# Placing the heads' query rows: by DMA transfers, or spread by TensorE and copied by ScalarE and VectorE

## Chip, cores and metric

The kernel runs on the 8 cores of one Trainium2 chip. Each core computes one half of the query rows of one of four sequences; the cores don't talk to each other. The metric is the device time in microseconds (us) of the slowest core. An execution's time is a little longer than its longest span, which the profile counts from a core's first to its last instruction.

## What is computed

The input is x of shape (4, 1024, 128). Two residual blocks follow each other:

```python
x = x + linear_attn(layernorm(x))   # q, k = exp(-0.5*(h@W + b)**2); per head sum(q*k) * (h@Wv + bv); @ Wo + bo
x = x + ffn(layernorm(x))
# ffn, per sequence of 1024 positions, 16 heads of 8 columns:
h = layernorm(x, ln1);  q, k, v = h@wq, h@wk, h@wv
y = x' + softmax(causal(q k^T) / sqrt(8)) v @ wo + bo
h = layernorm(y, ln2);  top 2 of 8 experts by h@gate_w, softmax of the two scores as weights
out = y + sum_e weight_e * (silu(h@w1[e]) * (h@w2[e])) @ w3[e]
```

All of it is float32. Where the kernel uses the one-pass format (`F32R`), it splits a number into a head (the rounded value) and a rest (what the rounding left), and multiplies the parts.

## The kernel before

**Tiling.** A core handles one sequence's 1024 key positions in `NC = 4` chunks of 256 (`W`), of which 128 per chunk (`WQ`) are its own query positions. The 16 heads are 4 groups (`NG`) of 4 heads (`HG`).

**Order.** No engine's order is written by hand. `work_order()` is a list planner: each unit of work has an engine, a duration, a lag and the units it waits for, and the planner lays the units out in time, each engine in the order of their planned starts. The program then issues each engine's units in that order, so an engine that waits for one unit holds all behind it. Where the plan of TensorE has a gap, up to the first `exponents` unit, it puts in `filler` matmuls, whose result nobody reads and which keep the clock up. They write to PSUM bank 7.

**First part (the head of the program).** After 8 warm-up matmuls (L1093), each chunk goes through a long dependent chain: layernorm statistics on VectorE, `turn` (L1111, transpose), `turned` (ScalarE, L959), `forms` (L1120, L1121), `values` (L1127), `squares` (ScalarE, L965 and L966), `square_sum` (VectorE, L695), `features` (ScalarE, L978), `coeff` (L1133), `mix` (VectorE, L702), `mix_out` (L1140), `x1` (VectorE, L708), the second statistics (L663 to L723, with the power on GpSimd, L591), `x1_normal` (VectorE, L732), `turn1` (L1149), `turned1` (ScalarE, L984), and then the projections `q` (L1160), `k` (L1167) and `v` (L1174). The four chunks overlap on five engines.

**Query rows.** The scores are matmuls over 128 rows in which each head has its own 32 rows (`qop`, zero elsewhere) and each of a head's 8 columns takes 4 rows: parts of the number, and one row for the row's maximum. `q` makes all parts at once, with a weight in which each column stands three times (4 matmuls, one bank, `bQ`). `q_heads` (ScalarE, L990) writes signed heads, `q_rests` (VectorE, L740) the rests, into `qparts`. Then `q_rows` moves them to their places in `qop`, with four DMA issues per chunk on ScalarE's own queue:

```python
for i in range(HG):
    rows = slice(ROWS * i, ROWS * (i + 1))
    a.dma_start(qop[rows, :, i % SHARE, c * WQ:(c + 1) * WQ], qparts[rows, :, :])
```

In the planner `q_rows` costs ScalarE 0.3 us a chunk and lands 3.3 us later. The keys are split by `k_heads` (ScalarE, L995) and `k_rests` (VectorE, L746) and moved by `k_rows`, three transfers a chunk on SyncE's queue (L521). `q_rests` of a chunk waits until the chunk before has landed.

**Second part.** 96 `scores` matmuls (L1200) feed 96 `maximum` units (VectorE, L767). The maxima of a group become rows: `max_spread` (ScalarE, L1020), `turn_max` (L1220), `max_heads` (ScalarE, L1027), `max_rows` (VectorE, L778), and `max_placed`, a transfer on SyncE's queue (L526). `turn_max` uses the bank of `q` (5), so that the first one waits for the last chunk's `q_rests`. Only then do the 80 `exponents` matmuls (L1235), the exponentials (ScalarE, L1037) and the `context` matmuls (L1260) begin, interleaved with the remaining scores and with the experts' `up` (L1322) and `down` (L1344) matmuls to the end. `exponents` 0 is the end of the head of the program, in the sense used below.

Of the kernel before, what the change touches and what calls it, by code (L numbers as in the profile page):

```python
# [36 lines left out]
WARM_UP = 8  # L37
# [26 lines left out]
PAIRS = [(c, j) for c, (_, h) in enumerate(CONTEXTS) for j in range(0, (h + 1) * HALF // BLOCK, 2)]  # L64

# [44 lines left out]
def work_order():  # L110
# [31 lines left out]
    for c in range(NC):  # L142
# [7 lines left out]
        pe("turn", c, 0.3, ("x_normal", c), *if_(c, ("turned", c - 1), ("values_out", c - 1)))  # L150
# [22 lines left out]
        act("k_heads", c, 0.27, ("k", c))  # L173
# [5 lines left out]
        unit("act", "q_rows", c, 0.3, 3.3, ("q_rests", c), *if_(c == 0, ("zero_queries", 0), ("zero_queries", 1)),  # L179
             *if_(c == 2, ("zero_queries", 2), ("zero_queries", 3)))  # L180
        sp("k_rows", c, 1.35, 2.2, ("k_rests", c), *if_(c == 0, ("keys_set", 0)))
# [95 lines left out]
    while todo:  # L277
        u = todo[-1]
        left = [f for f, _ in follow[u] if f not in far]
        if left:  # L280
# [6 lines left out]
            "x1_variance", "x1_root", "x1_normal", "turn1", "turned1", "q", "k", "v", "q_heads", "k_heads", "v_out", "q_rests", "k_rests", "q_rows",  # L287
# [69 lines left out]
def build_program(nc):  # L357
# [12 lines left out]
    with ExitStack() as ctx:  # L370
# [129 lines left out]
        with nc.Block() as block:  # L500
# [427 lines left out]
            def _(act):  # L928
# [57 lines left out]
                def q_heads(c):  # L986
                    act.wait_ge(sem("q"), c + 1)
                    if c:
                        act.wait_ge(sem("q_rests"), c)
# [434 lines left out]
```

## Time and profile before

| | before |
|---|---|
| time, median of 3 runs | 167.57 us (167.45 to 167.81) |
| the profiled execution's time | 167.18 us |
| its slowest core (4), span | 165.4 us |
| spans of the eight cores | 161.9 to 165.4 us |
| TensorE matmul busy | 148.3 us (90%) |
| VectorE / ScalarE / GpSimd busy | 114.8 / 92.9 / 49.4 us |

Busy time of TensorE includes fillers and stretches at half clock, and overlapped ends of pipelined matmuls, so that it is no measure of useful work. DMA issues are not counted as busy: a ScalarE that issues transfers looks idle. In a timeline an engine's queue has a name of its own (ACTq, SPq).

### The profile page before, as it was taken

The numbers are of one execution on the slowest core, as the hardware profiler recorded it, in microseconds if no ns is written. First come the engines' busy times: TensorE is split into PE (matmuls) and PEld (weight loads), VectorE is DVE, ScalarE is ACT, GpSimd is POOL, SyncE is SP. The second block draws the span as 40 slices with busy tenths as digits, with TensorE's granted clock in tenths as the row PEclk, the third lists the DMA queues.
The fourth block names the chain that finished last, engine by engine and source line by source line (L and its number), as shares of the span: only waits on it lengthen the run. The fifth ranks groups of instructions, "written<-read, shape, count | busy, mean of one in ns | idle before, by whom it ended". The sixth has DMA issues, their size and how long they took to land.

```text
span 165.4 us, 3575 instructions; the slowest of 8 cores (161.9 to 165.4 us)
## 1 busy us (share of the span) xinstructions
PE 148.3 (90%) x1168; PEld 107.4 (65%) x1168; DVE 114.8 (69%) x426; ACT 92.9 (56%) x214; POOL 49.4 (30%) x81
## 2 busy tenths in 40 slices
PE   7299996699849999999999999999999998889993
PEld 2178785577426565555555666666677797789992
DVE  6664670969949997789999986984221459865663
ACT  6734572414729865653767576795786667233320
POOL 7681110116999980000010021110321345300000
PEclk9957999779999999999999999999999999999998
DMA  4667965131530002200000000000000000010001
GB/s 96 132 274 228 261 273 159 67 97 38 186 97 13 8 8 68 71 0 8 6 0 10 0 4 8 0 2 12 0 4 0 2 4 0 7 29 0 2 0 32
DMA packets 7538, 9.11 MB, mean 55 GB/s; under 512 B 864, under 2 KB 6752, under 8 KB 7136
## 3 DMA queue, kind: packets, MB, share of 16 engines
q1 hardware_dynamic: 5072, 7.51, 14.5%
q10 hardware_dynamic: 2448, 1.38, 3.1%
q8 instruction: 9, 0.15, 0.4%
q14 instruction: 9, 0.07, 0.2%
HBM read 4.70 MB, written 0.26 MB: 30 GB/s over the span
## 4 chain that ended last, share of the span: by engine, by line
PE 71%; DVE 11%; ACTq 5%; issue 4%; ACT 4%; DMA 3%; DVEq 0%
PE ps L1322 13%; PE ps L1200 12%; PE ps L1260 11%; PE ps L1235 11%; PE ps L1344 9%; ACTq L951 5%; DMA xs<-x 3%; PE ps L1102 3%; PE ps L1242 2%; PE ps L1160 2%; DVE unread L767 2%; PE ps L1220 1%; DVE bn L663 1%; PE ps L1120 1%; PE ps L1111 1%
## 5 line engine op out<-in xcount | busy, mean ns | idle before, releaser
L1037 ACT ACTIVATE probs<-ps 128x512 f32<-128x512 f32 (+1 forms) x80 | 42.2, 555 | 16.2 <-PE ps L1242 9.6
L767 DVE CUSTOM_DVE_ANT_0 unread<-ps,hidden_s 128x512 bf16<-128x512 f32 (+1 forms) x64 | 37.2, 614 | 4.3 <-PE ps L1200 4.1
L1200 PE MATMUL ps<-kop,qop 128*128 128x512 f32 (+1 forms) x96 | 37.6, 430 | 1.2 <-DVE rowmax L767 1.0
L1235 PE MATMUL ps<-qop,kop 128*128 128x512 f32 (+1 forms) x80 | 30.9, 415 | 0.2 <-ACT probs L1037 0.2
L642 POOL TENSOR_TENSOR w_s<-shared 128x256 f32<-128x256 f32 x16 | 11.6, 731 | 38.0 <-DVE shared L895 25.7
L1200 PEld LDWEIGHTS ps<-kop,qop 128*128 128x128 f32 x96 | 17.6, 195 | 8.1 <-DVE rowmax L767 4.1
L767 DVE CUSTOM_DVE_ANT_0 unread<-ps,hidden_s,first_max 128x256 bf16<-128x256 f32 (+1 forms) x32 | 18.7, 606 | 3.4 <-PE ps L1200 3.2
L1260 PE MATMUL ps<-probs,vop 128*9 128x256 f32 (+3 forms) x384 | 20.1, 327 | 0.2 <-ACT probs L1037 0.2
L1322 PE MATMUL ps<-h_head,w_head 128*128 128x256 f32 x64 | 19.6, 306 | 0.6 <-DVE w_s L902 0.6
L1235 PEld LDWEIGHTS ps<-qop,kop 128*128 128x128 f32 x80 | 14.9, 190 | 5.0 <-ACT probs L1037 2.6
L1344 PE MATMUL ps<-w_s 128*128 128x128 f32 x128 | 17.3, 278 | 0.8 <-DVE shared L915 0.8
L1322 PE MATMUL ps<-h_rest,w_head 128*128 128x256 f32 x64 | 17.9, 279 | 0.0
L1322 PE MATMUL ps<-h_head,w_rest 128*128 128x256 f32 x64 | 17.8, 278 | 0.0
L1344 PEld LDWEIGHTS ps<-w_s 128*128 128x128 f32 x128 | 15.6, 191 | 1.3 <-issue 1.0
L1322 PEld LDWEIGHTS ps<-h_head,w_head 128*128 128x128 f32 x64 | 12.1, 189 | 2.4 <-issue 1.2
L1078 ACT ACTIVATE w_s<-ps 128x256 f32<-128x256 f32 x16 | 6.1, 384 | 13.3 <-PE ps L1322 13.3
L915 DVE SCALAR_TENSOR_TENSOR shared<-ps,wc,shared 128x128 f32<-128x128 f32 x32 | 9.7, 344 | 5.2 <-PE ps L1344 5.1
L1260 PEld LDWEIGHTS ps<-probs,vop 128*9 128x9 f32 x384 | 8.1, 90 | 7.9 <-issue 1.7
L895 DVE SCALAR_TENSOR_TENSOR shared<-shared,ps 128x256 f32<-128x256 f32 x16 | 6.6, 414 | 9.3 <-ACT shared L1066 9.3
L1322 PEld LDWEIGHTS ps<-h_rest,w_head 128*128 128x128 f32 x64 | 12.1, 189 | 0.1
L1102 PE MATMUL ps<-still 128*128 128x256 bf16 x56 | 12.2, 325 | 0.0
L1322 PEld LDWEIGHTS ps<-h_head,w_rest 128*128 128x128 f32 x64 | 12.0, 188 | 0.0
(130 smaller groups left out, 240.0 us busy)
## 6 DMA issues: line engine op xcount, KB each, us to landing
w_s<-w SPq DMA_DIRECT2D x3, 1024.0 KB, 10.4
kop<-kparts SPq DMA_DIRECT2D x12, 128.0 KB, 2.1
qop<-qparts ACTq DMA_DIRECT2D x16, 64.0 KB, 2.4
hidden_s<-later_params SPq DMA_DIRECT2D x1, 678.0 KB, 5.4
xs<-x SPq DMA_DIRECT2D x4, 128.0 KB, 4.6
kop<-kparts SPq DMA_DIRECT2D x1, 512.0 KB, 6.3
mix_s<-mix_params ACTq DMA_DIRECT2D x1, 323.5 KB, 4.8
qop<-maxrows SPq DMA_DIRECT2D x8, 32.0 KB
```

Source lines behind the costliest of these rows:

```text
L642: g_.tensor_tensor(hid_early[m % 2][:, k, :], gated[u % 2], up_copy[u % 2], ALU.mult)\
L767: v.tensor_tensor_reduce(out=unread[n % 2][:, 0:end - at], in0=max_b[n % MAX_BANKS][:, 0:end - at], in1=hidden[:, SEQ - W * (t + 1) + at:S ...
L895: v.scalar_tensor_tensor(gated[u % 2], tanh[u % 2], 1.0, up_bank(u, 0), ALU.add, ALU.mult)\
L915: v.scalar_tensor_tensor(xo[:, t, :], down_bank(m)[:, i * P:(i + 1) * P], wc[:, t, e:e + 1], xo[:, t, :], ALU.mult, ALU.add).then_inc(sem( ...
L951: a.dma_start(qop[rows, :, i % SHARE, c * WQ:(c + 1) * WQ], qparts[rows, :, :])\
L1037: a.activation(probs_of(m)[:, i:i + n, at:at + w], exp_b[e % EXP_BANKS][:, 0:n * w].rearrange("p (i q) -> p i q", i=n), ACT.Exp, scale=SCALE)\
L1102: t_.matmul(ps[:, 7, 0:FILLER], still[:, :], still[:, :].unsqueeze(1).to_broadcast([P, FILLER // P, P]), start=True, stop=True)
L1200: t_.matmul(max_b[n % MAX_BANKS][:, 0:end - at], queries_of(g, i, slice(t * P, (t + 1) * P)), keys_of(g, i, slice(at, end)), start=True, s ...
L1235: last = t_.matmul(to, kop[:, g, (j + s) * P:(j + s + 1) * P].bitcast(F32R), qop[:, g, i:i + n, h * HALF + first:(h + 1) * HALF].bitcast(F ...
L1260: last = t_.matmul(pvb[32 * i:32 * i + HD + 1, first:HALF], vop[:, jj, g * HG + i, :], probs_of(m)[:, i, at:at + w], start=jj == 0, stop=m ...
L1322: last = t_.matmul(up_bank(u, n), w[:, e, k * P:(k + 1) * P].bitcast(F32R), t[:, half(h)].bitcast(F32R), start=i == 0, stop=i == 2)
L1344: last = t_.matmul(down_bank(m)[:, t * P:(t + 1) * P], hid[:, k, t * P:(t + 1) * P], w3_s[:, e, k, :], start=k == 0, stop=k == KH - 1)
```

## The change

Queries no longer travel by DMA. The steps are these.

- `q` makes only one of the three parts' rows (`by_part` fills place 1 of 4) and leaves its accumulation in `bQ` open. `k` gets a second matmul, `wqc_s` (the plain query weight) over the own 128 positions, into columns 256 to 383 of the keys' bank.
- `q_heads` rounds that compact form to `qhead` (128 rows by 128). `q_spread`, four `F32R` matmuls with a table of signs (1, -1, 1, 0), adds heads to all rows of `bQ`, which then holds head, rest and head.
- `q_place` (ScalarE) and `q_place_v` (VectorE) copy each head's 32 rows of `bQ` (4 groups by 128) to `qop`. Of the four copies per chunk ScalarE does 2, 2, 4 and 4, VectorE the rest.
- The table of signs and the extra weight make `later_params` 638 columns longer (128 rows, 4 bytes: 327 KB); `signs`, a ScalarE copy of 128x512, rounds the table once.
- `values` moves to the second half of the bank of `v` (7). `turn` no longer waits for `values_out`; `v` of chunk 0 waits for the `values_out` of all chunks.
- Fillers and warm-up write to the keys' bank (6). The warm-up has 20 matmuls, not 8, and the planner's gap count begins at 7.3, not 6.3. A filler waits for `k_rests` and `q_heads` of the chunks before it.
- `k_rows` issues its first two transfers after `k_heads`, the third after `k_rests`.
- `turn_max` 0 waits for the placing of chunk 3.

```diff
-WARM_UP = 8
+WARM_UP = 20
+PLACED_BY_ACT = (2, 2, 4, 4)
-        pe("turn", c, 0.3, ("x_normal", c), *if_(c, ("turned", c - 1), ("values_out", c - 1)))
+        pe("turn", c, 0.3, ("x_normal", c), *if_(c, ("turned", c - 1)))
-        pe("q", c, 0.85, ("turned1", c), *if_(c, ("q_rests", c - 1)))
-        pe("k", c, 0.43, ("turned1", c), ("q", c), *if_(c, ("k_rests", c - 1)))
-        pe("v", c, 0.43, ("turned1", c), ("k", c), *if_(c, ("v_out", c - 1)))
-        act("q_heads", c, 0.7, ("q", c), *if_(c, ("q_rows", c - 1)))
+        pe("q", c, 0.9, ("turned1", c), *if_(c, ("q_place", c - 1)), *if_(0 < c <= 2, ("q_place_v", c - 1)))
+        pe("q_spread", c, 0.4, ("q_heads", c), ("q", c))
+        pe("k", c, 0.68, ("turned1", c), *if_(c, ("k_rests", c - 1), ("q_heads", c - 1)))
+        pe("v", c, 0.45, ("turned1", c), ("k", c), ("q", c), ("v_out", c - 1) if c else ("values_out", NC - 1))
+        if c == 0:
+            act("signs", c, 0.5, ("values_out", 0))
+        act("q_heads", c, 0.22, ("k", c), *if_(c, ("q_spread", c - 1)))
+        act("q_place", c, 0.5 * PLACED_BY_ACT[c], ("q_spread", c), ("signs", 0), ("zero_queries", 0), ("zero_queries", 1))
+        if PLACED_BY_ACT[c] < HG:
+            dve("q_place_v", c, 0.6 * (HG - PLACED_BY_ACT[c]), ("q_spread", c), ("zero_queries", 0), ("zero_queries", 1))
-        dve("q_rests", c, 0.62, ("q_heads", c), *if_(c, ("q_rows", c - 1)))
-        unit("act", "q_rows", c, 0.3, 3.3, ("q_rests", c), ...)
-        sp("k_rows", c, 1.35, 2.2, ("k_rests", c), *if_(c == 0, ("keys_set", 0)))
+        sp("k_rows", c, 1.85, 2.2, ("k_heads", c), *if_(c == 0, ("keys_set", 0)))
...
-        pe("turn_max", c, 0.25, ("max_spread", c), *if_(c == 0, ("q_rests", NC - 1)))
+        pe("turn_max", c, 0.25, ("max_spread", c), *if_(c == 0, ("q_place", NC - 1)))
...
-    filled, clock, values = [], 6.3, 0
+    filled, clock, keys = [], 7.3, 0
...
+        def head_rows(c, i):
+            rows = slice(ROWS * i, ROWS * (i + 1))
+            return qop[rows, :, i, c * WQ:(c + 1) * WQ].bitcast(F32R), bQ[rows, :].rearrange("p (g q) -> p g q", g=NG)
...
-                def q_rests(c):
-                    dve.wait_ge(sem("q_heads"), c + 1)
-                    if c:
-                        dve.wait_ge(q_rows_in[c - 1], HG * 16)
-                    v.scalar_tensor_tensor(qparts[:, :, :].bitcast(F32R), bQ.rearrange("p (g q) -> p g q", g=NG), is_rest,
-                                           qhead, ALU.mult, ALU.subtract).then_inc(sem("q_rests"), 1)
+                def q_place_v(c):
+                    dve.wait_ge(sem("q_spread"), c + 1)
+                    ...
+                    for i in range(PLACED_BY_ACT[c], HG):
+                        v.tensor_copy(*head_rows(c, i)).then_inc(sem("q_place_v"), 1)
...
+                def signs(_):
+                    act.wait_ge(sem("later_params_loaded"), 16)
+                    a.copy(signs_s[:, :].bitcast(F32R), signs_f).then_inc(sem("signs"), 1)
+                def q_place(c):
+                    act.wait_ge(sem("q_spread"), c + 1)
+                    ...
-                    for i in range(HG):
-                        rows = slice(ROWS * i, ROWS * (i + 1))
-                        a.dma_start(qop[rows, :, i % SHARE, c * WQ:(c + 1) * WQ], qparts[rows, :, :])\
-                            .then_inc(q_rows_in[c], 16)
+                    for i in range(PLACED_BY_ACT[c]):
+                        a.copy(*head_rows(c, i)).then_inc(sem("q_place"), 1)
...
+                def q_spread(c):
+                    if c == 0:
+                        pe.wait_ge(sem("signs"), 1)
+                    pe.wait_ge(sem("q_heads"), c + 1)
+                    for g in range(NG):
+                        last = t_.matmul(bQ[:, g * WQ:(g + 1) * WQ], signs_s[:, g * P:(g + 1) * P].bitcast(F32R),
+                                         qhead.bitcast(F32R), start=False, stop=g == NG - 1)
+                    last.then_inc(sem("q_spread"), 1)
```

## Rows read from the trace of the kernel before

**Rows 1.** Span and mean granted clock of each core:

```profile
core 4: 165.4 us, clock 0.966
core 6: 161.9 us, clock 0.978
```

**Rows 2.** Matmuls of L1235 on cores 4 and 6: min/median/max ns, first to last start:

```profile
L1235 PE MATMUL ps<-qop,kop x80: 279/397/502, 52.1 to 129.4; 128*128 128x512 f32 x56, 128*128 128x384 f32 x16, 128*128 128x256 f32 x8
...
L1235 PE MATMUL ps<-qop,kop x80: 279/398/502, 48.9 to 125.9; 128*128 128x512 f32 x56, 128*128 128x384 f32 x16, 128*128 128x256 f32 x8
```

**Rows 3.** Stretches: length; busy of PE, PEld, DVE, ACT, POOL; granted clock; DMA:

```profile
52.10:108.50 56.40, 55.57 (x471) 34.11 (x473) 49.72 (x172) 37.42 (x90) 13.08 (x19) 1.00 0.05 14
...
20.00:27.00 7.00, 6.84 (x47) 5.94 (x46) 3.76 (x14) 3.79 (x10) 0.70 (x1) 1.00 0.57 224
...
31.00:32.00 1.00, 0.72 (x4) 0.61 (x4) 1.00 (x7) 0.34 (x1) 0.69 (x1) 0.67 0.18 65
```

**Rows 4.** ScalarE and its queue in order of time, core 4, 24 to 49 us:

```profile
24.02 3.99 ACTq L951 DMA_DIRECT2D qop<-qparts  x4
28.11 0.47 ACT L965 ACTIVATE shared<-ps,mix_s 128x256 f32<-128x256 f32 x1 [3.56 <-issue]
...
32.72 2.56 ACTq L951 DMA_DIRECT2D qop<-qparts  x4
35.37 0.56 ACT L984 ACTIVATE shared<-ps,mix_s 128x256 f32<-128x256 f32 x1 [4.03 <-PE ps L1149]
...
39.48 2.60 ACTq L951 DMA_DIRECT2D qop<-qparts  x4
...
45.48 3.15 ACTq L951 DMA_DIRECT2D qop<-qparts  x4
48.67 0.46 ACT L1027 ACTIVATE maxheads<-ps,hidden_s 32x256 fp32r<-32x256 f32 x1 [3.56 <-issue]
```

**Rows 5.** TensorE in order of time, core 4, chosen units:

```profile
8.18 0.69 PE L1111 MATMUL ps<-ident,shared 128*128 128x128 f32 x2 [3.23 <-DVE shared L688]
...
9.52 1.10 PE L1120 MATMUL ps<-shared,mix_s 128*128 128x256 f32 x2
10.41 1.06 PE L1121 MATMUL ps<-shared,mix_s 128*128 128x256 f32 x2
...
13.40 0.64 PE L1111 MATMUL ps<-ident,shared 128*128 128x128 f32 x2
...
14.25 0.61 PE L1133 MATMUL ps<-shared,headones 128*128 128x256 f32 x2
...
17.98 0.70 PE L1133 MATMUL ps<-shared,headones 128*128 128x256 f32 x2
18.52 0.59 PE L1120 MATMUL ps<-shared,mix_s 128*128 128x256 f32 x2
18.95 0.59 PE L1121 MATMUL ps<-shared,mix_s 128*128 128x256 f32 x2
...
24.17 0.59 PE L1121 MATMUL ps<-shared,mix_s 128*128 128x256 f32 x2
...
39.86 1.16 PE L1160 MATMUL ps<-shared,hidden_s 128*128 128x128 f32 x8
...
45.59 0.38 PE L1220 MATMUL ps<-ident,spread 128*32 128x128 f32 x2
```

**Rows 6.** Groups by line and shape, 8 to 53 us: busy us, mean ns, idle before:

```profile
L990 ACT ACTIVATE probs<-ps,hidden_s 128x512 fp32r<-128x512 f32 x4 | 2.8, 694 | 1.7 <-PE ps L1160 1.7
L778 DVE SCALAR_TENSOR_TENSOR maxrows<-ps,hidden_s,maxheads 32x256 fp32r<-32x256 f32 x2 | 0.9, 470 | 2.4 <-ACT maxheads L1027 2.4
L740 DVE SCALAR_TENSOR_TENSOR qparts<-ps,hidden_s,probs 128x512 fp32r<-128x512 f32 x4 | 3.0, 746 | 0.0
L746 DVE TENSOR_TENSOR kparts<-ps,kparts 128x256 fp32r<-128x256 f32 x4 | 1.7, 414 | 0.4 <-ACT kparts L995 0.4
```

**Rows 7.** The page's groups, whole span: busy us, mean ns, idle before:

```profile
L1037 ACT ACTIVATE probs<-ps 128x512 f32<-128x512 f32 (+1 forms) x80 | 42.2, 555 | 16.2 <-PE ps L1242 9.6
```

**Rows 8.** Chain that ended last, in order of time: start, us, what:

```profile
91.38 0.90 PE ps L1322 x6
```

More of the change, by code:

```diff
@@ L193, in work_order @@
         w = min(BANK, W * (t + 1) - at)
-        pe("scores", n, 0.06 + w / 2300, ("q_rows", t), ("k_rows", t),
-           (("values_out", NC - 1), ("squares", NC - 1), ("mix", NC - 1))[n] if n < MAX_BANKS else
+        pe("scores", n, 0.06 + w / 2300, ("q_place", t), ("q_place_v", min(t, 1)), ("k_rows", t),
+           (("turned", NC - 1), ("squares", NC - 1), ("mix", NC - 1))[n] if n < MAX_BANKS else
            ("maximum", n - MAX_BANKS))
@@ L286, in work_order @@
             "squares", "values_out", "square_sum", "features", "coeff", "mix", "mix_out", "x1", "x1_stats", "x1_moments",
-            "x1_variance", "x1_root", "x1_normal", "turn1", "turned1", "q", "k", "v", "q_heads", "k_heads", "v_out", "q_rests", "k_rests", "q_rows",
+            "x1_variance", "x1_root", "x1_normal", "turn1", "turned1", "q", "k", "v", "q_heads", "k_heads", "v_out", "q_spread", "k_rests", "q_place", "q_place_v",
             "k_rows"}
@@ L342, in work_order @@
             clock = math.inf
-        if start[u] - clock > 0.1 and (values == 0 or start["v_out", values - 1] + units["v_out", values - 1][2] < clock):
-            filled.append(("filler", (values, max(1, int((start[u] - clock) * FILLED * 2400 / FILLER)))))
+        if start[u] - clock > 0.1 and (keys == 0 or max(start[k, keys - 1] + units[k, keys - 1][2] for k in ("k_rests", "q_heads")) < clock):
+            filled.append(("filler", (keys, max(1, int((start[u] - clock) * FILLED * 2400 / FILLER)))))
         filled.append(u)
-        values += u[0] == "v"
+        keys += u[0] == "k"
         clock = max(clock, start[u] + units[u][1])
@@ L353 @@
 MIX_COLS = 4 * D + D + 7
[L354 removed]
+LATER_COLS = W + BLOCK + NG * P + 4 * D + EXPERTS + 2 + D + NG * P
 def build_program(nc):
@@ L986, in q_heads @@
                 def q_heads(c):
[L987 removed]
+                    act.wait_ge(sem("k"), c + 1)
                     if c:
[L989 to L991 removed]
+                        act.wait_ge(sem("q_spread"), c)
+                    a.copy(qhead.bitcast(F32R), bK[:, W:W + WQ]).then_inc(sem("q_heads"), 1)
                 def k_heads(c):
@@ L1078, in silu_unit @@
                     a.activation(silu[n % 3], up_bank(u, 0), ACT.Silu).then_inc(sem("silu"), 1)
-                units = {"keys_set": keys_set, "zero_queries": zero_queries, "q_rows": q_rows, "turned": turned, "squares": squares, "values_out": values_out, "features": features,
+                units = {"keys_set": keys_set, "zero_queries": zero_queries, "signs": signs, "q_place": q_place, "turned": turned, "squares": squares, "values_out": values_out, "features": features,
                          "turned1": turned1, "q_heads": q_heads, "k_heads": k_heads, "v_out": v_out, "w_heads": w_heads, "max_spread": max_spread, "max_heads": max_heads,
@@ L1172, in v_unit @@
                         pe.wait_ge(sem("v_out"), c)
+                    else:
+                        pe.wait_ge(sem("values_out"), NC)
                     for t in range(CH):
@@ L1196, in scores @@
                     if n < MAX_BANKS:
-                        pe.wait_ge(sem(("values_out", "squares", "mix")[n]), NC)
+                        pe.wait_ge(sem(("turned", "squares", "mix")[n]), NC)
                     else:
@@ L1207, in misc_free @@
                     if n == 0:
-                        kind, count = {MISC_BANK: ("q_rests", NC), TAIL_BANK: ("exponential", len(EXPS)),
+                        if bank == MISC_BANK:
+                            q_placed(NC - 1)
+                        kind, count = {MISC_BANK: ("q_spread", NC), TAIL_BANK: ("exponential", len(EXPS)),
                                        LATE_DOWN_BANK: ("maximum", len(MAXIMA))}[bank]
@@ L1347, in _ @@
                 units = {"filler": filler, "turn": turn, "forms": forms, "values": values, "coeff": coeff, "mix_out": mix_out,
-                         "turn1": turn1, "q": q_unit, "k": k_unit, "v": v_unit, "scores": scores, "turn_max": turn_max,
+                         "turn1": turn1, "q": q_unit, "q_spread": q_spread, "k": k_unit, "v": v_unit, "scores": scores, "turn_max": turn_max,
                          "exponents": exponents, "context": context, "turn_context": turn_context,
```

76 lines of the change are left out of this document (45 added, 31 removed).

## The prediction

> **What bounds the kernel now.** I read the cores first, then each core's first `exponents` matmul, then the stretches by engine, then the timelines of ScalarE and TensorE in the head of the program.
>
> The cores' spans run from 161.9 to 165.4 us [rows 1], and the first L1235 starts at 52.1 us on core 4, the last to end, and at 48.9 on core 6, the first [rows 2]. Span less that start is 113.3 and 113.0 us: whatever a core loses in its head, it carries to the end. Behind that start TensorE has no gaps: it is busy 55.57 of the 56.40 us up to 108.5 [rows 3]. VectorE, which makes the maxima there, is busy 49.72 of them [rows 3], so it has 6.7 us to spare. So the question is by how much `exponents` 0 moves, and what is then left to be done behind it.
>
> In the head of core 4 three things hold it up.
>
> - ScalarE's queue is closed while it issues `q_rows`: 3.99, 2.56, 2.60 and 3.15 us for four transfers each, 12.3 us in all, where the planner counts 0.3 a chunk. Behind the first stands `squares` of chunk 3, which runs at 28.11 after 3.56 us without work [rows 4], though its `forms` (L1121) had ended by 24.76 [rows 5]. Behind the last stands `max_heads` 0 at 48.67, again 3.56 us [rows 4], while `turn_max` 0 had ended by 45.97 [rows 5].
> - The granted clock. Chunk 0's `forms` pair starts at 9.52 and 10.41, 0.89 us apart; chunk 2's at 18.52 and 18.95, 0.43 apart [rows 5]: TensorE came back at half rate (1.2 GHz of 2.4) after 3.23 us of idleness. The same again behind the hole that `squares` 3 leaves: granted clock 0.67 in the stretch from 31 to 32 us [rows 3].
> - The landing. `q` of chunk 3 starts at 39.86 and `turn_max` 0 at 45.59 [rows 5], 5.7 us for split and placing.
>
> **The change, part by part, for core 4; gains are positive.**
>
> *Start clock.* Twenty warm-up matmuls instead of eight should run into the first transpose at 8.18. From chunk 1's transpose (13.40) to its `coeff` (17.98) is 4.6 us at mostly full clock; from chunk 0's (8.18) to its `coeff` (14.25) it is 6.1 [rows 5]. Gain 1.5, and some filler time more: I take 1.9. Bounds 0 (the clock does not come in time) and 2.6 (half of the cold pieces).
>
> *Signs.* One ScalarE operation of 128x512, 0.56 to 0.69 us [rows 6, 7], in the chain of chunk 0 if it stands ahead of `features` 0, and with it the wait for a `later_params` that is half as long again. I take -0.5; bounds 0 and -1.5.
>
> *First issue gone.* `squares` 3 could run at about 24.8, not 28.11: 3.3 us. In its place stand two copies of chunk 0. A 32-row copy of 512 elements is not in the trace. A 32-row operation of 256 elements takes VectorE 0.470 us, a 128-row one 0.414 [rows 6]: rows don't count, elements do. So 128x512 is the nearest: 0.555 mean for the exponential [rows 7] to 0.694 for `q_heads` [rows 6], and I take 0.55 since issue overlaps. Two copies 1.1; gain 2.2 (bounds 0 and 3.3). And without the hole, no second cold stretch: chunk 3's `mix_out` and the first scores lie in it; 0.6 (0 to 1.5, from one us of clock 0.67 to three at half).
>
> *Chunk 3, from `q` to `turn_max` 0.* Now 5.7. Then: `k` with its extra 128 columns (0.43 + 0.22 from half of it) and `q` (1.0) on TensorE 1.65, `q_heads` beside them, `q_spread`, four copies on ScalarE 2.2, and about 0.2 for each of two hand-overs. `q_spread` is not in the trace either. Six one-pass matmuls of 256 columns take 0.90 us [rows 8], 0.15 each, and four of half the width thus 0.3 to 0.6; I take 0.5. Sum 4.8, gain 0.9; I take 0.8 for hand-overs missed. Bounds -1.0 (the copies at 0.69 and `q` held by chunk 2's copies, since `bQ` is one bank) and 2.0.
>
> *Last issue gone.* `max_heads` 0 stands at 45.97 + 0.2 instead of 48.67: 2.5. Bounds 1.0 and 2.7: the copies are already counted.
>
> *What TensorE pays.* 0.22 for the extra columns and 0.5 for the spread are 0.7 a chunk. Between 20 and 27 us it is busy 6.84 of 7.00 [rows 3]; two chunks fall there, 1.4 us, of which I hide 0.5, because `v` of chunks 0 and 1 (0.45 each) moves behind `values_out` 3 and fillers go. -0.9; bounds 0 and -2.9 (four chunks, nothing hidden). *What VectorE pays:* four copies (some 0.6 each) for four `q_rests` (0.75 each [rows 6]) is even, but all four come in chunks 0 and 1: -0.4, bounds 0 and -1.1.
>
> *At nothing:* the other issues (2.56, 2.60) stood mostly in waits for `turn1` and `k` [rows 4]; their room takes the copies of chunks 1 and 2. `turn` no longer waits for `values_out`, which had ended before it; the cover is ScalarE's order, and without it 0.3. `v` 0 waits for `values_out` 3, and `turned1` 2 behind it for `v` 0; `values_out` 3 should be done near 25 us, ahead of chunk 2's transpose; if not, each us of it is one of chunk 2. `k_rows` starts a `k_rests` earlier, 0.4, nobody's last wait but for `scores` 0. SyncE's queue holds nothing else there. The 327 KB more delay the expert weights by under 2 us, and they are read only behind 42 us.
>
> *Scores left over.* A shorter head has room for fewer of the scores that were done in it. Each moved behind `exponents` 0 costs TensorE about 0.3. I take two: -0.6; bounds 0 and -3.3 (eleven).
>
> Sum: 1.9 - 0.5 + 2.2 + 0.6 + 0.8 + 2.5 - 0.9 - 0.4 - 0.6 = 5.6 us. `exponents` 0 on core 4 near 52.1 - 6.2 = 45.9. The profiled execution becomes 167.18 - 5.6 = 161.6; it lay 0.4 under the median, so the median becomes 162.0.
>
> A rule to weigh: rows 6 show 32 rows costing as much as 128. The Trainium skill, "Trainium Kernel Development and Optimization", Best Practices, says "Always tile to 128 partitions". This change breaks it on purpose. By it one 128-row copy of 0.55 would do where four take 2.2, and the trace agrees with its reason: the copies of chunk 3 are the longest new piece of the path. The page "PSUM — Partial Sum Buffer", PSUM bank collisions, says that two engines may be in one bank at a time if they are in different groups of 32 rows. The copies of ScalarE (rows 0 to 63) and VectorE (64 to 127) are; no row here shows it.
>
> **Rivals.**
>
> *1. The head shortens more (12%).* The planner now has honest costs for ScalarE, and the 5.7 us of landing and all cold stretches go. Speaks for it: clock 2.6, first issue 3.3, and 1.5, chunk 3 2.0, last 2.7, less 2.4 of the costs: 9.7 less one us of left scores, some 8.7: 158.9. Against: ScalarE and VectorE have their own full stretches.
>
> *2. VectorE becomes the bound behind the head (10%).* Its spare there is 6.7 us. Eleven maxima left over are about 11 x 0.6 = 6.6 us, and with `max_rows` late nothing is spare; TensorE then gets holes. The 5.6 shrinks by 2.7 for the scores and by up to 1 for holes: 165.7.
>
> *3. Placing is no cheaper than issuing (5%), slower.* `q_place` waits on ScalarE for `q_spread`, which waits on TensorE behind whatever is ahead of it in order; `turned1`, `squares` and `features` of other chunks stand behind. Already 4.03 us passed before L984 at 35.37, with an issue inside [rows 4]. Copies are 12 x 0.55 = 6.6 us, issues were 12.3: from 1.4 us of waiting per chunk (5.7 / 4) placing costs as much as before, and the costs of TensorE, VectorE and signs (1.8) then win. At 2.5 us per chunk it loses 4.4 + 1.8, less the clock's 1.9 and 2.5 at the end: 1.8 slower, 169.4. Against: a planner that knows the copies' costs sees this wait.
>
> *4. It isn't the queries (4%).* If the keys' transfers hold the first scores as before and chunk 3's chain ends no sooner, only clock less costs is left: within 0.2%, 167.6.
>
> **How the numbers follow.** The forecast (162.0, own range 159.5 to 165) has 69%, the rivals 12, 10, 5 and 4. 0.2% (0.3 us) is about what can be told from no change. Faster: 69 + 12 + 10 = 91%; same 3%; slower 6%. The range, 158.6 to 165.9, takes in rivals 1 and 2 nearly whole; the bounds of costs and gains would reach further only if all went one way.
>
> **What would show it.** Right: no L951 on ScalarE's queue; the step between chunk 0's L1120 and L1121 near 0.43; no hole of TensorE between 27 and 30 us and no cold stretch behind it; copies of 0.5 to 0.7; `max_heads` 0 within 0.3 of `turn_max` 0; L1235 first at 44.5 to 47.5; span less that start 113 to 114.5. Wrong: that difference at 116 or more (rival 2), ScalarE waiting before copies (rival 3), warm-up that ends behind the first x_normal at half clock.

## The result, and the profile after

The changed kernel takes 160.23 us (median of 4 runs, 159.75 to 160.41); the kernel before took 167.69 (167.45 to 167.96) beside it. The ratio is 0.955, with an interval of 0.9524 to 0.9577: 7.5 us faster, where 5.6 were forecast. The sign and the place are as forecast, and the size is 1.9 us too small. The profiled execution takes 160.41 us and its spans are 155.7 to 158.7 us. A few executions ran in a slower state of the chip; the ratios below leave them out and the medians in us don't, which moves none of these by more than 0.2 us.

First the cores of the profiled execution after: span and mean granted clock.

```profile
core 0: 158.7 us, clock 0.995
...
core 3: 155.7 us, clock 0.997
```

Then the matmuls of `exponents` (L1278 after, L1235 before), on cores 0 and 4: min/median/max ns, first to last start.

```profile
L1278 PE MATMUL ps<-qop,kop x80: 280/397/502, 43.8 to 121.1; 128*128 128x512 f32 x56, 128*128 128x384 f32 x16, 128*128 128x256 f32 x8
...
L1278 PE MATMUL ps<-qop,kop x80: 279/397/502, 42.1 to 119.4; 128*128 128x512 f32 x56, 128*128 128x384 f32 x16, 128*128 128x256 f32 x8
```

The slowest core's first one starts at 43.8 us, where core 4 had 52.1 before [rows 2]: 8.3 us. Over the eight cores the mean start goes from 50.4 to 43.1, which is 7.3. From the first to the last of the 80 matmuls it is 77.3 us before and after. So the whole gain lies in the head of the program, as forecast; behind it core 0 loses 1.6 us of it again (see the table of the forecast's terms).

The stretches of core 0 after, with the columns of [rows 3]:

```profile
43.80:100.20 56.40, 55.58 (x471) 34.09 (x473) 49.70 (x172) 37.84 (x91) 15.15 (x22) 1.00 0.05 15
8.20:27.50 19.30, 18.15 (x115) 14.95 (x114) 14.93 (x54) 12.19 (x32) 6.30 (x9) 1.00 0.82 269
27.50:29.90 2.40, 2.40 (x20) 2.21 (x19) 2.13 (x7) 1.60 (x5) 0.00 (x0) 1.00 0.33 113
29.90:43.80 13.90, 13.59 (x82) 9.82 (x81) 12.88 (x58) 11.14 (x26) 11.42 (x11) 1.00 0.17 60
```

The first row answers to the first of [rows 3], the same length from the first `exponents`: TensorE 55.58 against 55.57 us, VectorE 49.70 against 49.72. Nothing changed there. The other three cover the head from 8.2 us on: clock 1.00 throughout, and no hole at 27.5 to 30 us.

ScalarE in order of time, core 0, from 12 to 45 us:

```profile
12.75 0.62 ACT L962 CAST signs_s<-hidden_s 128x512 fp32r<-128x512 f32 x1 [0.98 <-DMA hidden_s<-later_params]
13.28 0.41 ACT L996 ACTIVATE shared<-shared 128x256 f32<-128x256 f32 x1
...
19.69 0.47 ACT L983 ACTIVATE shared<-ps,mix_s 128x256 f32<-128x256 f32 x1 [0.90 <-PE ps L1138]
...
23.80 1.16 ACT L970 CAST qop<-ps 32x512 fp32r<-32x512 f32 x2
...
30.44 2.38 ACT L970 CAST qop<-ps 32x512 fp32r<-32x512 f32 x4 [1.29 <-PE ps L1193]
...
33.11 0.57 ACT L1002 ACTIVATE shared<-ps,mix_s 128x256 f32<-128x256 f32 x1
34.73 0.27 ACT L1008 CAST qhead<-ps 128x128 fp32r<-128x128 f32 x1 [1.05 <-PE ps L1206]
...
36.25 2.38 ACT L970 CAST qop<-ps 32x512 fp32r<-32x512 f32 x4 [0.98 <-PE ps L1193]
...
39.15 1.14 ACT L1024 CAST w_head<-w_s 128x512 fp32r<-128x512 f32 x2
40.19 0.46 ACT L1044 ACTIVATE maxheads<-ps,hidden_s 32x256 fp32r<-32x256 f32 x1
```

`squares` of chunk 3 (L983) runs at 19.69, not 28.11 [rows 4], so 8.4 us earlier. `max_heads` 0 (L1044) runs at 40.19, not 48.67, and nothing is issued ahead of it. The copies of chunks 2 and 3 wait 1.29 and 0.98 us for `q_spread`.

TensorE in order of time, core 0, chosen units:

```profile
8.23 0.38 PE L1128 MATMUL ps<-ident,shared 128*128 128x128 f32 x2
...
9.17 0.67 PE L1137 MATMUL ps<-shared,mix_s 128*128 128x256 f32 x2
9.67 0.59 PE L1138 MATMUL ps<-shared,mix_s 128*128 128x256 f32 x2
...
13.74 0.70 PE L1150 MATMUL ps<-shared,headones 128*128 128x256 f32 x2 [0.78 <-ACT shared L996]
...
17.53 0.38 PE L1128 MATMUL ps<-ident,shared 128*128 128x128 f32 x2
...
33.88 0.59 PE L1205 MATMUL ps<-shared,hidden_s 128*128 128x256 f32 x2
...
39.30 0.40 PE L1263 MATMUL ps<-ident,spread 128*32 128x128 f32 x2
...
43.77 0.40 PE L1278 MATMUL ps<-qop,kop 128*128 128x512 f32 x1
```

The last `turn` (chunk 3) is at 17.53, chunk 3's projections start (with `k`, L1205, now ahead of `q`) at 33.88, where `q` was at 39.86 [rows 5], and `turn_max` 0 is at 39.30 against 45.59.

Groups of 8 to 45 us by shape, core 0: busy us, mean ns, idle before. These are the operations that [rows 6] had to stand in for.

```profile
L970 ACT CAST qop<-ps 32x512 fp32r<-32x512 f32 x12 | 6.9, 574 | 2.5 <-PE ps L1193 2.3
...
L757 DVE CAST qop<-ps 32x512 fp32r<-32x512 f32 x4 | 2.8, 693 | 0.7 <-PE ps L1193 0.7
```

### The profile page after: what moved, and what is told of

Read it like the earlier page. It is cut to its first block, busy times and chain, and to the rows that moved or that the text cites. A ratio compares the mean times of both kernels' runs of the same rounds, so it can differ in the third digit from the quotient of the medians.

```text
span 158.7 us, 3626 instructions; the slowest of 8 cores (155.7 to 158.7 us)
## 1 busy us (share of the span) xinstructions
PE 148.7 (94%) x1184; PEld 107.2 (68%) x1184; DVE 116.2 (73%) x426; ACT 97.9 (62%) x227; POOL 49.5 (31%) x81
## 4 chain that ended last, share of the span: by engine, by line
PE 79%; DMA 8%; DVE 6%; issue 2%; ACT 2%; DVEq 0%
PE ps L1241 14%; PE ps L1365 13%; PE ps L1278 11%; PE ps L1303 11%; PE ps L1387 9%; DMA hidden_s<-later_params 5%; DMA xs<-x 3%; PE ps L1184 3%; PE ps L1285 2%; DVE unread L783 2%; PE ps L1120 2%; PE ps L1157 1%; PE ps L1263 1%; PE ps L1150 1%; PE ps L1215 1%
## 5 line engine op out<-in xcount | busy, mean ns | idle before, releaser
L1278 PE MATMUL ps<-qop,kop 128*128 128x512 f32 (+1 forms) x80 | 30.9, 416 | 0.2 <-ACT probs L1054 0.2
L1278 PEld LDWEIGHTS ps<-qop,kop 128*128 128x128 f32 x80 | 14.9, 190 | 5.1 <-ACT probs L1054 2.6
L1285 PE MATMUL ps<-unseen,identb 128*128 128x128 bf16 (+1 forms) x48 | 11.8, 247 | 0.0
```

The costliest lines, as they stand in the source:

```text
L1278: last = t_.matmul(to, kop[:, g, (j + s) * P:(j + s + 1) * P].bitcast(F32R), qop[:, g, i:i + n, h * HALF + first:(h + 1) * HALF].bitcast(F ...
L1285: last = t_.matmul(to.rearrange("p (i q) -> p i q", i=n)[:, :, 0:BLOCK], identb[:, :], unseen[:, 0:n, :], start=False, stop=True)
```

## Experiments

The forecast's theory was a sum: a slow clock at the start, a first and a last issue on ScalarE, each worth about 2 us, and the values' bank worth nothing. Two rivals came up once the result was known. By the first the move of the values decides, since it changes the order of work. By the second the transfers' one buffer and their landings had held the chain, and not ScalarE's time. Where I name a planned start, it is the one that `work_order()` of that run's kernel gives. "Start" below is the first `exponents` matmul of the core that has it last. The first four kernels ran beside a median of the kernel before of 167.59 us, the others beside 167.40 or 167.17; ratios carry the comparison.

### The parts, alone and in pairs

`values_back`: the changed kernel with the values in the bank of `turn` again.

```diff
-        pe("turn", c, 0.3, ("x_normal", c), *if_(c, ("turned", c - 1)))
+        pe("turn", c, 0.3, ("x_normal", c), *if_(c, ("turned", c - 1), ("values_out", c - 1)))
-        pe("v", c, 0.45, ..., ("v_out", c - 1) if c else ("values_out", NC - 1))
+        pe("v", c, 0.45, ..., *if_(c, ("v_out", c - 1)))
-        bT0, bV = bT[:, 0:W], bV2[:, W:2 * W]
+        bT0, bV = bT[:, 0:W], bT[:, W:2 * W]
...
```

> The changed kernel with the values back in the bank of turn, and turn waiting for values_out again. Forecast's theory (the values' bank is worth nothing): 160.2 us, as the changed kernel, within 0.3. Rival (the early turn of chunks 2 and 3 is what moved squares 3 from 28.1 to 19.7 us): at least 2 us slower than the changed kernel, 162.2 or more, with squares 3 at 22 or later and a later first exponents matmul by the same amount.

Measured: 165.1 us, ratio 0.9865 (0.9816 to 0.9914), start 48.8. The part that I had costed at nothing is worth 4.9 us of the 7.5 (5.3 by the ratios). On its core 2, TensorE and ScalarE in order of time:

```profile
11.61 0.41 PE L1129 MATMUL ps<-ident,shared 128*128 128x128 f32 x2 [0.30 <-ACT shared L990]
...
23.84 0.38 PE L1129 MATMUL ps<-ident,shared 128*128 128x128 f32 x2
...
48.57 0.40 PE L1277 MATMUL ps<-qop,kop 128*128 128x512 f32 x1
```

```profile
19.97 0.48 ACT L990 ACTIVATE shared<-ps,mix_s 128x256 f32<-128x256 f32 x1
...
27.41 0.47 ACT L983 ACTIVATE shared<-ps,mix_s 128x256 f32<-128x256 f32 x1 [1.22 <-PE ps L1139]
...
37.76 0.56 ACT L1002 ACTIVATE shared<-ps,mix_s 128x256 f32<-128x256 f32 x1 [2.36 <-PE ps L1167]
```

`turn` of chunk 3 comes at 23.84, not at 17.53. It isn't waiting for `values_out` 2 (L990), which had ended at 20.45. It stands behind the projections of chunk 0 and the second transpose of chunk 1, where the planner put it. The plans show how. With the wait, `turn` of chunks 1 and 2 is planned when `values_out` of the chunk before is done, at 10.56 and 14.50 us instead of 9.50 and 12.60. `values_out` 2 is then done at 18.64 in the plan, and by that time other units are ready for TensorE too, so that `turn` of chunk 3 goes from 15.42 to 21.87. The wait costs its place in the order, and from then on chunk 3 is some 4.7 us late: `turned1` (L1002) at 37.76 against 33.11, and the first `exponents` at 48.57 against 43.77.

`warm_back`: the changed kernel with the old warm-up.

```diff
-WARM_UP = 20
+WARM_UP = 8
-    filled, clock, keys = [], 7.3, 0
+    filled, clock, keys = [], 6.3, 0
```

> The changed kernel with 8 warm-up matmuls and the planner's gap count from 6.3 as before. Forecast's theory (the start clock is worth 1.9): 162.1 us, forms of chunk 0 at half clock on the slowest core. Rival (the chains of VectorE and ScalarE hide it, since coeff 0 came only 0.5 us earlier than before): 160.2 to 160.8.

Measured: 159.51 us, ratio 0.953 (0.9473 to 0.9586), start 44.4. Core 2, TensorE in order of time:

```profile
8.12 0.69 PE L1128 MATMUL ps<-ident,shared 128*128 128x128 f32 x2 [2.40 <-DVE shared L704]
...
9.46 1.10 PE L1137 MATMUL ps<-shared,mix_s 128*128 128x256 f32 x2
10.35 1.06 PE L1138 MATMUL ps<-shared,mix_s 128*128 128x256 f32 x2
...
14.44 0.59 PE L1150 MATMUL ps<-shared,headones 128*128 128x256 f32 x2
```

The slow clock is back: `forms` of chunk 0 are 0.89 us apart, as in [rows 5], and `coeff` 0 comes 0.7 later than with the long warm-up (14.44 against 13.74). Nothing of that can be seen in the time. The last start moves by 0.3 us (44.1 to 44.4) and the median doesn't grow; at the upper end of the interval the old warm-up would cost some 0.6 us. The first steps of chunk 0 aren't the ones that everything waits for.

`queries_alone`: the changed kernel with both edits above, that is, the kernel before with the new placing of the queries, what comes with it in the planner (the copies' costs), the first key transfers after `k_heads`, and fillers in the keys' bank.

```diff
+ the edits of values_back
+ the edits of warm_back
```

> The changed kernel with both undone: values back in the bank of turn, warm-up of 8. Only the spread and copied queries, and the first key transfers after k_heads, are left. Forecast's theory (5.6 less 1.9 of the clock): 164.0 us. Rival (queries carry nearly all, the rest is chaff): 160.5 to 161.5. Rival (the values' bank carries half): 165 or more.

Measured: 164.53 us, ratio 0.9827 (0.9771 to 0.9883), start 49.0. So the placing with these brings 3.1 us. The forecast's own theory had 164.0 here.

`values_alone`: the kernel before with the values in bank 7, and the fillers and warm-up in the keys' bank.

```diff
-        pe("turn", c, 0.3, ("x_normal", c), *if_(c, ("turned", c - 1), ("values_out", c - 1)))
+        pe("turn", c, 0.3, ("x_normal", c), *if_(c, ("turned", c - 1)))
-        pe("v", c, 0.43, ..., *if_(c, ("v_out", c - 1)))
+        pe("v", c, 0.43, ..., ("v_out", c - 1) if c else ("values_out", NC - 1))
-        bT0, bV = bTV[:, 0:W], bTV[:, W:2 * W]
+        bT0, bV = bTV[:, 0:W], bV2[:, W:2 * W]
-        t_.matmul(ps[:, 7, 0:FILLER], ...
+        t_.matmul(bK[:, 0:FILLER], ...
```

> The kernel before with only the values moved to the other bank, turn released, and fillers and warm-up (still 8) in the keys' bank. Forecast's theory: 167.7 us, within 0.3 of before. Rival (the early turns matter by themselves): 165.5 or less, with squares 3 ahead of the first transfer issue on ScalarE's queue and no hole of TensorE at 27 us.

Measured: 166.63 us, ratio 0.994 (0.9906 to 0.9974), start 51.6, between the two expectations. ScalarE and its queue in order of time, core 5:

```profile
20.50 0.48 ACT L965 ACTIVATE shared<-ps,mix_s 128x256 f32<-128x256 f32 x1 [0.90 <-PE ps L1120]
...
24.88 2.67 ACTq L951 DMA_DIRECT2D qop<-qparts  x4
...
31.40 2.50 ACTq L951 DMA_DIRECT2D qop<-qparts  x4
34.02 0.57 ACT L984 ACTIVATE shared<-ps,mix_s 128x256 f32<-128x256 f32 x1 [4.67 <-PE ps L1148]
...
38.33 2.52 ACTq L951 DMA_DIRECT2D qop<-qparts  x4
...
42.68 0.70 ACT L990 ACTIVATE probs<-ps,hidden_s 128x512 fp32r<-128x512 f32 x1
...
44.94 2.51 ACTq L951 DMA_DIRECT2D qop<-qparts  x4
```

Chunk 3 is early here too: `squares` (L965) at 20.50, `turned1` (L984) at 34.02, 5.2 us ahead of the kernel before (39.25). But then its `q_heads` (L990) comes only at 42.68, 0.7 ahead of before (43.40). The issues follow one another every 6.5 to 6.9 us, and the gain is gone by the time chunk 3 has passed them.

The four together, as gains over the kernel before: values alone 1.0 us, queries alone 3.1, both 8.1 (`warm_back`), and all with the long warm-up 7.5. The two parts bring 4.0 us more together than the sum of each. My reading of the two timelines is that one brings chunk 3 forward and the other lets it through.

### What was costly about the transfers

`values_two_bufs`: `values_alone` with two buffers `qparts`, so that a chunk's `q_rests` waits for the landing of the chunk before the last.

```diff
-        act("q_heads", c, 0.7, ("q", c), *if_(c, ("q_rows", c - 1)))
+        act("q_heads", c, 0.7, ("q", c), *if_(c, ("q_rests", c - 1)))
-        dve("q_rests", c, 0.62, ("q_heads", c), *if_(c, ("q_rows", c - 1)))
+        dve("q_rests", c, 0.62, ("q_heads", c), *if_(c >= 2, ("q_rows", c - 2)))
-        qparts = sb("qparts", [P, NG, WQ])
+        qparts = [sb(f"qparts{i}", [P, NG, WQ]) for i in range(2)]
```

> values_alone with two buffers for the query parts, so that the split of a chunk waits for the transfers of the chunk before last. Queries still travel by 16 transfers issued on ScalarE's queue. Theory A (the chain split, four issues, landing, next split, some 6.6 us a chunk, is what keeps values_alone at 166.6): 163 us or less, first exponents at 47 or earlier. Theory B (the time in which ScalarE's queue is closed for its own work is what keeps it): within 0.7 of values_alone, 166 to 167.

Measured: 168.26 us, ratio 1.005 (1.0013 to 1.0088), start 51.0: slower than the kernel before, by little, and slower than both expectations. ScalarE and its queue, core 6:

```profile
23.50 2.72 ACTq L951 DMA_DIRECT2D qop<-qparts  x4
26.32 0.69 ACT L990 ACTIVATE probs<-ps,hidden_s 128x512 fp32r<-128x512 f32 x1 [2.53 <-issue]
...
32.51 2.59 ACTq L951 DMA_DIRECT2D qop<-qparts  x4
35.21 0.56 ACT L984 ACTIVATE shared<-ps,mix_s 128x256 f32<-128x256 f32 x1 [2.94 <-issue]
...
42.62 2.70 ACT L1007 CAST w_head<-w_s 128x512 fp32r<-128x512 f32 x5
...
46.47 0.46 ACT L1027 ACTIVATE maxheads<-ps,hidden_s 32x256 fp32r<-32x256 f32 x1
```

The chain over the one buffer is gone: from the first to the third issue it is 9.0 us (23.50 to 32.51), where `values_alone` has 13.5 (24.88 to 38.33). And the time went up. Of ScalarE's five holes of over 1 us between 23 and 45 us, four are issues. Before `turned1` of chunk 3 it does nothing for 2.94 us; the transposes that it reads had ended at 33.41, so the issue holds it for 1.8 of them. Seven `w_heads` copies (3.84 us) are ahead of `max_heads` 0. From 30.5 to 35.8 us TensorE is busy for only 1.97 of 5.30 us, and then it runs cold again; its stretch on the same core:

```profile
35.80:37.90 2.10, 2.08 (x9) 2.08 (x10) 0.00 (x0) 0.00 (x0) 1.94 (x3) 0.50 0.34 106
```

The granted clock is 0.50, that is, 1.2 GHz. So the one buffer alone is not the cause. The plan says why nobody saw it coming: with an issue at 0.3 us it puts `exponents` 0 at 40.96 us, earlier than in any other plan here, and the last core reaches it at 51.0.

`values_sp_two`: the same two buffers, but the four issues on SyncE's queue, told to the planner as 2.5 us of SyncE and a landing of 2.2.

```diff
-        unit("act", "q_rows", c, 0.3, 3.3, ("q_rests", c), ...)
+        unit("sp", "q_rows", c, 2.5, 2.2, ("q_rests", c), ...)
-                        a.dma_start(qop[rows, :, i % SHARE, ...], qparts[rows, :, :])
+                        sp.dma_start(qop[rows, :, i % SHARE, ...], qparts[c % 2][rows, :, :])
```

> values_two_bufs with the 16 query transfers issued from SyncE's queue, in the planner too (2.5 us each chunk). ScalarE issues none, VectorE never waits for the chunk before. If issue on ScalarE costs besides the chain: 1 to 2.5 us faster than values_two_bufs. If SyncE's queue, now 28 transfers long, becomes the bound, the keys come late: as slow as values_two_bufs or slower. What is left against the changed kernel is the landing and the serial issue.

Measured: 161.51 us, ratio 0.965 (0.9592 to 0.9708), start 44.7. With two buffers and told costs near the real ones, the transfers themselves, unchanged in size and number, are nearly as good as the copies once ScalarE doesn't issue them.

`two_bufs_cost`: `values_two_bufs`, issues on ScalarE, with one line of the planner changed.

```diff
-        unit("act", "q_rows", c, 0.3, 3.3, ("q_rests", c), ...)
+        unit("act", "q_rows", c, 2.6, 2.2, ("q_rests", c), ...)
```

> values_two_bufs (queries by 16 transfers issued on ScalarE, two buffers, values moved) with the planner told what an issue costs ScalarE: 2.6 us a chunk and 2.2 behind it, in place of 0.3 and 3.3. If what costs is that the order was made for a ScalarE that seemed free: 163.5 or less, against 168.3. If ScalarE's 10 us of issue cost wherever they stand: 166 or more.

Measured: 161.06 us, ratio 0.9641 (0.9602 to 0.968), start 44.9. ScalarE and its queue, core 2:

```profile
24.73 2.72 ACTq L951 DMA_DIRECT2D qop<-qparts  x4
...
32.32 0.56 ACT L984 ACTIVATE shared<-ps,mix_s 128x256 f32<-128x256 f32 x1
...
33.71 2.73 ACTq L951 DMA_DIRECT2D qop<-qparts  x4
...
36.54 0.69 ACT L990 ACTIVATE probs<-ps,hidden_s 128x512 fp32r<-128x512 f32 x1 [3.12 <-issue]
...
38.59 2.58 ACTq L951 DMA_DIRECT2D qop<-qparts  x4
41.22 0.47 ACT L1027 ACTIVATE maxheads<-ps,hidden_s 32x256 fp32r<-32x256 f32 x1 [2.73 <-issue]
```

This is the clearest of the runs. The same units run, and an issue closes ScalarE for the same 2.6 to 2.7 us, yet it is 7.2 us faster than `values_two_bufs`. Only the order differs, and with it the number of fillers (34 for 42): `turned1` of chunk 3 (32.32) is now ahead of chunk 2's issue (33.71) and not behind it, one `w_heads` copy and not seven is ahead of `max_heads` 0, and that comes 5.3 us earlier (41.22 against 46.47). In this variant the cost of the issues was above all that the plan took ScalarE for free while they ran.

The line also tells a shorter landing, 2.2 for 3.3 us, and issue and landing together are longer than before, 4.8 for 3.6. The planner can tell the two apart, though no run has a time for it. Given 0.3 and 4.5 (the same 4.8), it leaves ScalarE's order exactly as in `values_two_bufs`. Given 2.6 and 1.0 (the old 3.6), it puts `turned1` 3 ahead of `q_rows` 2 and two `w_heads` ahead of `max_heads` 0. So it is the issue's cost that moves them. The plan got later by it, from 40.96 to 42.08 for `exponents` 0; the last core's start went from 51.0 to 44.9.

`sp_two_only`: `values_sp_two` with the values left in the bank of `turn`, so the kernel before with two buffers and SyncE's queue.

```diff
+ the edits of values_sp_two on the kernel before, without those of values_alone
```

> The kernel before (values in the bank of turn, turn waits for them) with two buffers for the query parts and the 16 transfers issued from SyncE's queue. If the values' move and the freed ScalarE are worth something only together: 164.5 or more, as queries_alone. If a freed ScalarE alone is enough: 161.5 to 162.5, as values_sp_two, and the values' move is then worth under 1 us in it.

Measured: 162.64 us, ratio 0.9723 (0.9674 to 0.9772), start 45.8. Here the values' move is worth 1.1 us, not 4.9, and the intervals of the two ratios overlap: what it brings depends on the order that the rest leaves.

`values_sp`: `values_sp_two` with one buffer.

```diff
-        act("q_heads", c, 0.7, ("q", c), *if_(c, ("q_rests", c - 1)))
+        act("q_heads", c, 0.7, ("q", c), *if_(c, ("q_rows", c - 1)))
-        dve("q_rests", c, 0.62, ("q_heads", c), *if_(c >= 2, ("q_rows", c - 2)))
+        dve("q_rests", c, 0.62, ("q_heads", c), *if_(c, ("q_rows", c - 1)))
-        qparts = [sb(f"qparts{i}", [P, NG, WQ]) for i in range(2)]
+        qparts = sb("qparts", [P, NG, WQ])
```

> values_sp_two with one buffer for the query parts, as before the change: the split of a chunk waits for the landing of the chunk before. If the chain over that buffer (issue 2.6, landing 2.4, split 0.7, head 0.7 and what is between) matters once ScalarE is free: 165 us or more, first exponents 4 us later than in values_sp_two. If not: 161.5 to 162.5.

Measured: 163.63 us, ratio 0.98 (0.9757 to 0.9844), start 51.0. The second buffer is worth some 2 us here, between the two expectations. Its start (51.0) is nearly as late as in `values_alone` (51.6), though it is 3 us faster. Its order differs: span less start is 111.7 on its slowest core, against 113.3 before. With another order the start of `exponents` is no measure of the time.

### The signs, the changed kernel again, and the best of both

`signs_late`: the changed kernel with the copy of the table behind `squares` 2.

```diff
-            act("signs", c, 0.5, ("values_out", 0))
+            act("signs", c, 0.5, ("squares", 2))
```

> The changed kernel with the copy of the table of signs released by squares 2 instead of values_out 0, so that ScalarE does not stand for the longer parameter load (0.98 us, and 0.6 for the copy) ahead of features 0. If that stand is on the path: 0.6 to 1.3 us faster than after_again, coeff 0 near 13.0 instead of 13.7. If the chains of chunks 1 to 3 set the pace: within 0.3 of it.

`after_again`: the changed kernel, unchanged, beside it.

> The changed kernel itself, to be compared with signs_late on one chip: 159.8 to 160.4 us.

Measured: 159.59 us, ratio 0.9547 (0.9502 to 0.9591), for the late signs, and 159.8 us, 0.9555 (0.951 to 0.96), for the changed kernel. `coeff` 0 comes 0.56 us earlier (13.18 on core 2, against 13.74), and the time doesn't show it.

`late_warm8`: both small repairs together.

```diff
+ the edit of signs_late
+ the edits of warm_back
```

> The changed kernel with the table of signs released by squares 2 and with the old warm-up of 8. If each is worth what it showed alone (0 to 0.6): 159.2 to 159.6 us. If chunk 0 is hidden behind the later chunks in any case: 159.6 to 160.2, as the changed kernel.

Measured: 159.53 us, ratio 0.9551 (0.9518 to 0.9584). Nothing beyond the changed kernel can be told. No version that ran beats it by more than the interval.

| kernel | median us | ratio (95%) | last start |
|---|---|---|---|
| changed kernel, first run | 160.23 | 0.955 (0.9524 to 0.9577) | 44.1 |
| `after_again` | 159.8 | 0.9555 (0.951 to 0.96) | 44.0 |
| `warm_back` | 159.51 | 0.953 (0.9473 to 0.9586) | 44.4 |
| `two_bufs_cost`, transfers on ScalarE | 161.06 | 0.9641 (0.9602 to 0.968) | 44.9 |
| `values_sp_two`, transfers on SyncE | 161.51 | 0.965 (0.9592 to 0.9708) | 44.7 |
| `queries_alone` | 164.53 | 0.9827 (0.9771 to 0.9883) | 49.0 |
| `values_alone` | 166.63 | 0.994 (0.9906 to 0.9974) | 51.6 |
| `values_two_bufs` | 168.26 | 1.005 (1.0013 to 1.0088) | 51.0 |

## Why the forecast was right, and where it was wrong

| step | forecast, us | measured, us | from |
|---|---|---|---|
| up to chunk 3's projections (clock, signs, first issue, second cold stretch, TensorE and VectorE pay) | 2.9 | 6.0 | 39.86 - 33.88 |
| chunk 3 to `turn_max` 0 | 0.8 | 0.3 | (45.59 - 39.86) - (39.30 - 33.88) |
| last issue | 2.5 | 2.0 | (52.09 - 45.59) - (43.77 - 39.30) |
| scores left over | -0.6 | 0 | 27 done before, 27 after |
| behind the first `exponents` | 0 | -1.6 | 113.3 before, 114.9 after |
| the profiled execution | 5.6 | 6.8 | 167.18 - 160.41 |

The measured column compares core 4 before with core 0 after, the slowest of each. The medians, at 7.5, are a little further apart than the profiled executions.

**The step that failed** stands under *At nothing*: "`turn` no longer waits for `values_out`, which had ended before it; the cover is ScalarE's order, and without it 0.3". Putting the wait back costs 4.9 us. For chunk 3 the row was read rightly: TensorE stands idle for that wait neither before nor in `values_back` (for chunk 1 it does, 0.30 us at 11.61, behind fillers that had hidden the rest). But the order is computed from the waits. Without it the planner put `turn`, `forms` and `squares` of chunk 3 ahead of the projections of chunks 0 and 1, and `squares` 3 came 8.4 us earlier, not the 3.3 that I had from lifting the issue in front of it. I moved each unit to where its queue would let it go in the old order and never asked for the new one.

**The start clock**, 1.9 us in the sum, is worth nothing that can be told. The trace showed what I forecast, the pair of `forms` 0.50 apart, not 0.89, and `coeff` 0 half a microsecond sooner in spite of the signs. But `warm_back` runs at half clock there and isn't slower, so its lower bound of 0 was the right value. I had taken a shorter chain of chunk 0 for a shorter head. The long warm-up (20 matmuls from 1.06 us on, 7.34 us busy in all) also runs up against the first transpose at 8.23, so that nothing is left between them. The signs, at -0.5, were the same error with the other sign.

**The first issue gone** (2.2) was undersized for the reason above. Its part can't be told from the order's by these runs: in `queries_alone` the issue is gone as well, and all of it brings 3.1. What the issues cost is best seen in the pair `values_two_bufs` and `two_bufs_cost`, where the order is worth 7.2 us and the closed queue stays.

**Chunk 3** went as described, with its gain 0.5 us too big. From `k` at 33.88 to `turn_max` 0 at 39.30 it is 5.42 us, of which 4.8 were forecast. Copies on ScalarE took 0.574 us each, against 0.55 assumed. `q_spread` held TensorE for 0.4 us, and ScalarE's first copy came 0.59 after its start (0.5 and a hand-over of 0.2 assumed). The rest, about 0.6, lies behind the copies: `v_out` 3 at 38.66 and `max_spread` 0 at 38.93 stand between their end and `turn_max`. What the prediction calls "the landing", the 5.7 us of before, holds no landing. `turn_max` 0 waited for `q_rests` 3 (44.70 to 45.44), whose transfers are only issued at 45.48, and VectorE had no idle time right ahead of it. The time lay in `q_heads` 3, at 43.40 for a `q` that had ended at 41.02: the issue at 39.48 and what was queued behind it were in its way.

**The last issue** was 0.5 too big. `max_heads` 0 is 0.5 us behind the end of `turn_max` 0, not within 0.3: two `w_heads` copies (39.15, 1.14 us) are in its way.

**VectorE's copies** took 0.693 us each, against "some 0.6", four of them in chunks 0 and 1. That 32 rows cost about as much as 128 is confirmed: 0.574 us for a copy of 32x512 on ScalarE, 0.600 for an exponential of 128x512. The 0.555 of [rows 7] that the prediction took for 128x512 is a mean over three sizes, with 128x384 (0.486) and 128x256 (0.373) in it. That 0.55 came so near is in part luck. The Trainium skill, "Trainium Kernel Development and Optimization", Best Practices, says to always tile to 128 partitions; its ground is that the memories require tensors of 128 rows. The 32-row copies ran all the same here. The ground that the prediction takes for the rule, the price, comes from this case's rows, and it is confirmed: the four copies of chunk 3 are 2.38 us of the 5.42.

**Behind the head** everything carried over one to one up to the last output. It is 36.0 us from the last `exponents` matmul to the end of the span before (129.4 to 165.4) and 37.6 after (121.1 to 158.7). Core 0's last two transfers are issued at 154.78 and its span ends 3.9 us later; on core 2 they are issued at 154.55 and the span, 157.0, ends 2.45 later. Before, core 4's were issued at 163.02 and its span ended 2.4 later. So 1.5 us of core 0's span are a late landing, and up to the issue the two orders take the same: 33.6 us before and 33.7 after. Why it lands late on some cores (0 and 4) stays open. On cores 1 and 5 it is some 35 us up to the issue; they have a colder stretch, with a granted clock of 0.67 and 0.73 between 131 and 136 us.

**The rivals.** The first (the head shortens more, 158.9) was partly so: the start of 43.8 on core 0 lies outside the band of 44.5 to 47.5, towards this rival, and the time lies between its price and the forecast. Its "honest costs" were the mechanism that I should have priced. (In its sum the 2.4 of costs hold 0.6 for left scores already, and a full us for them follows; with only the latter its price is 158.3.) VectorE as the bound is refuted by 49.70 of 56.40 us and by 27 scores done on both sides. Placing no cheaper than issuing is refuted: ScalarE waits 2.3 us for `q_spread` over all four chunks, 0.6 a chunk, and the price was 1.4. That it isn't the queries is refuted by the result and by `queries_alone` (3.1 us), though the queries alone are less than half of it.

**What stays open**: how much of the 7.5 us the kernel before would have gained from the honest cost of 2.6 us alone, with one buffer and the values in place. That wasn't run. Its plan doesn't promise much: with 2.6 and 2.2 in the kernel before, `exponents` 0 is planned at 48.08 us. The kernels whose plans count the copies, or the issues, near their real cost had their last start 1.7 (`signs_late`) to 4.3 us (`values_sp`) behind the plan; those with 0.3 us for four issues had it 8.3 (`values_alone`) to 10.1 us (the kernel before) behind. By an estimate from the first of these the start would be at 49.8 to 52.4, against 52.1 measured before. With one buffer the order alone would then bring at most some 2 us, and the 7.2 us of the pair above belong to the variant with two buffers and the values moved. The copies as such are worth some 1.4 us over the same transfers with an honest order (ratios 0.9555 and 0.9641), and the two intervals all but touch. In these 1.4 the long warm-up and the earlier key transfers are counted with the copies.

## What to carry to other kernels

Where a planner orders the work, a DMA issue is time of the engine that issues it: told as 0.3 us where it takes 2.6, it cost the variant with two buffers 7 us, many times what the planner's line seems to be about. The plan that looked best (`exponents` 0 at 40.96 us) ran slowest (168.26 us), so compare a plan with its trace before trusting a plan's gain. A wait that shows no idle time isn't free to keep or free to drop; ask what order follows from it before costing its removal at nothing. And a gain early in a chain (clock, warm-up, a table) counts only if the chain that ends last runs through it: look which chunk is late at the end, not which one starts slowly.

## What the runs showed of the hardware

- Four transfers of 64 KB, issued from ScalarE's queue, close ScalarE for 2.5 to 2.8 us, some 0.65 each, in the three variants with them (2.97 and 3.03 in two of 96 cases; 2.56 to 3.99 before [rows 4]). On SyncE's queue four take as long (2.58 us in `values_sp_two`): the issue costs the same, but there only the keys' transfers and those of the maxima stand behind it.
- ScalarE and VectorE read one PSUM bank at once, ScalarE rows 0 to 63 and VectorE rows 64 to 127 (chunk 0, core 0). VectorE's row below, and ScalarE's at 23.80 above, overlap by a microsecond, and ScalarE's two copies take 1.16 us, 0.58 each, where four without VectorE take 2.38, 0.60 each. There is no sign of one slowing the other. The Trainium skill, "PSUM — Partial Sum Buffer", PSUM bank collisions, lets two engines into one bank in different groups of 32 rows, and this trace agrees.

```profile
23.73 1.42 DVE L757 CAST qop<-ps 32x512 fp32r<-32x512 f32 x2 [0.17 <-PE ps L1193]
```

- The half clock at the start, 0.89 us between two matmul pairs instead of 0.50, changes the time by less than the interval. The half clock at 35.8 us in `values_two_bufs` comes behind 5.3 us in which TensorE was busy for 1.97, the last 1.46 of them idle.
